# Two weighted sums of routed tokens placed elsewhere in VectorE's step

## The diff under test

In the second step of each of the 16 pairs, `add_first` stands ahead of `gate_end` instead of behind it, and `add_second` stands behind `stats_b` instead of ahead of `merge`. Nothing is added or taken out, and the steps without sums are as before.

```diff
                 elif nxt:
                     gate_start(new)
+                if summed is not None:
+                    add_first(summed)
                 if nxt:
                     gate_end(new)
-                if summed is not None:
-                    add_first(summed)
                 combine(g, 3)
+                merge(g)
+                stats_b(g)
                 if summed is not None:
                     add_second(summed)
-                merge(g)
-                stats_b(g)
```

## The program it belongs to

```python
x = x + gnn0(layernorm(x), adj, nodemask)          # attention over the graph
x = x + ffn0(layernorm(x))                         # gate + 8 dense experts, weighted
x = x + gnn1(layernorm(x), adj)                    # three graph convolutions
x = x + moe(layernorm(x), expert_weights, expert_indices, w1, w2)
# moe: the 2048 tokens are the rows of expert_weights (2048 x 2); for each token
#   out[t] = w[t,0] * y[slot(t,0)] + w[t,1] * y[slot(t,1)]
```

## Baseline

| | before |
|---|---|
| median of 3 runs | 1185.19 us (1184.21 to 1188.05) |
| the profiled execution's own time | 1186.65 us |
| its span in the profile | 1184.5 us |
| PE busy | 1119.9 us (95%) |
| DVE busy | 899.8 us (76%) |
| POOL busy | 634.9 us (54%) |
| ACT busy | 574.4 us (48%) |
| share of PE in the chain that ended last | 74% |
| stage of the sums | about 769 to 1102 us of the span |
| granted TensorE clock in that stage | 1.00 |

### Its profile

The page is one execution under the profiler, slowest core; times in us unless marked ns, Lnnn a source line. Parts: engine busy times, 40 slices in busy tenths (PEclk is TensorE's granted clock), DMA queues, the critical chain, the costliest instruction groups (busy, mean ns, idle before and its releaser), DMA issues.

```text
span 1184.5 us, 28326 instructions
## 1 busy us (share of the span) xinstructions
PE 1119.9 (95%) x7123; PEld 983.4 (83%) x7123; DVE 899.8 (76%) x2584; ACT 574.4 (48%) x1571; POOL 634.9 (54%) x960
## 2 busy tenths in 40 slices
PE   3889995999999979999999999999999999999996
PEld 2666674788888879999999998888888888888885
DVE  6687774888888875777777765888888888888882
ACT  2566663334334456767677673433343333433332
POOL 3353331366666555777767662455555555555432
PEclk8999997999999999999999999999999999999996
DMA  6556654122222216666666652122221222212100
GB/s 168 173 192 216 218 171 162 30 74 73 69 73 73 90 49 203 198 217 218 218 217 198 220 172 77 43 69 69 73 69 62 69 69 73 69 62 69 51 21 20
DMA packets 129952, 137.83 MB, mean 116 GB/s; under 512 B 15773, under 2 KB 121721, under 8 KB 129913
## 3 DMA queue, kind: packets, MB, share of 16 engines
q1 hardware_dynamic: 126840, 128.99, 34.7%
q0 software_dynamic: 3072, 8.39, 2.0%
HBM read 98.02 MB, written 39.32 MB: 116 GB/s over the span
## 4 chain that ended last, share of the span: by engine, by line
PE 74%; DVE 10%; issue 8%; POOL 3%; ACT 2%; DMA 1%; DVEq 1%; SPq 0%; POOLq 0%; ACTq 0%
PE bank L88 20%; PE bank L89 19%; PE bank L90 19%; PE bank L1489 6%; PE bank L1404 2%; DVE msplit L1297 2%; PE bank L1506 2%; DVE msplit L1290 1%; PE bank L1390 1%; PE bank L1471 1%; PE bank L1444 1%; DVE xn L342 1%; DVE even L1192 1%; POOL rstd L335 1%; PE bank L1433 1%
## 5 line engine op out<-in xcount | busy, mean ns | idle before, releaser
L88 PE MATMUL bank<-wsplit,xT_lo 128*128 128x512 f32 x512 | 209.2, 409 | 1.4 <-ACT my L908 1.4
L599 POOL TENSOR_TENSOR aT_lo<-aT,aT_hi 128x256 fp32r<-128x256 f32 x128 | 96.1, 751 | 210.7 <-ACT aT L829 210.7
L89 PE MATMUL bank<-wsplit,xT_hi 128*128 128x512 f32 x512 | 203.2, 397 | 0.0
L90 PE MATMUL bank<-wsplit,xT_hi 128*128 128x512 f32 x512 | 202.2, 395 | 0.0
L824 ACT CAST aT_hi<-bank 128x256 fp32r<-128x256 f32 x192 | 71.5, 373 | 227.6 <-PE bank L1489 226.9
L680 POOL TENSOR_TENSOR h_lo<-hf,h_hi 128x512 fp32r<-128x512 f32 x92 | 159.4, 1759 | 34.6 <-ACT hf L903 34.2
L1192 DVE SCALAR_TENSOR_TENSOR even<-bank,gw,even 128x256 f32<-128x256 f32 x320 | 153.7, 480 | 9.0 <-PE bank L90 2.7
L90 PEld LDWEIGHTS bank<-wsplit,xT_hi 128*128 128x128 f32 x512 | 96.4, 188 | 23.8
L88 PE MATMUL bank<-mT_hi,msplit 128*128 128x256 f32 x368 | 106.5, 289 | 6.5 <-issue 4.6
L88 PE MATMUL bank<-gnn_hi,aT_lo 128*128 128x256 f32 x384 | 110.5, 288 | 1.6 <-POOL aT_lo L599 1.5
L90 PE MATMUL bank<-gnn_hi,aT_hi 128*128 128x256 f32 x384 | 109.3, 285 | 0.0
(11 more groups left out here) (193 smaller groups left out, 3221.0 us busy)
## 6 DMA issues: line engine op xcount, KB each, us to landing
wraw<-in_L_ffn_w_dram SPq DMA_DIRECT2D x46, 1024.0 KB, 5.4
kept<-st SPq DMA_DIRECT2D x64, 192.0 KB, 1.9
xa<-in_x_dram SPq DMA_DIRECT2D x64, 128.0 KB, 2.1
vin<-kept SPq DMA_DIRECT2D x64, 128.0 KB, 2.1
xin<-in_x_dram SPq DMA_DIRECT2D x64, 128.0 KB, 2.2
out_dram<-xo SPq DMA_DIRECT2D x64, 128.0 KB
routed_x<-zeros SPq DMA_DIRECT2D x23, 256.0 KB, 2.2
mx<-routed_x SPq DMA_DIRECT2D x23, 256.0 KB, 2.7
```

The lines of the kernel that those rows point to most:

```text
L88: pe.matmul(out, lhs_lo, rhs_hi, start=first, stop=False)
L89: pe.matmul(out, lhs_hi, rhs_lo, start=False, stop=False)
L90: return pe.matmul(out, lhs_hi, rhs_hi, start=False, stop=last)
L599: nc.gpsimd.tensor_tensor(aT_lo[l][:, :], aT[l][:, :], aT_hi[l][:, :].bitcast(F32), ALU.subtract).then_inc(sem(f"aT{l}_split"), 1)
```

## Forecast, written ahead of the run

The prediction took TensorE to bound the stage, waiting on VectorE behind the sums; both moves together give it about 0.35 us a pair, 16 x 0.35 = 5.6 us, so 1179.6 us, range 1174.8 to 1184.6.

## Measured

The edit saved 0.57% of the run time.

The changed kernel takes 1179.45 us (median; 1176.88 to 1180.53) beside 1184.93 us for the kernel before in the same comparison (1184.21 to 1188.05): the ratio is 0.9943, with a 95% interval of 0.9930 to 0.9955, so it is faster: by 5.5 us between the medians, by 6.8 us (5.3 to 8.3) as the ratio has it. The prediction said 1179.6 us.

A forecast was written before the change was run, and what follows sets the result against it.

The forecast's parts named there:

- What bounds the stage: TensorE, busy almost without a gap; the sums cost it 0.73 us a pair, 11.7 us over 16, the most recoverable.
- That a gain on VectorE reaches TensorE: In the step behind the sums, TensorE waits for VectorE's rows and gate weights; about 0.35 us a pair reaches it.
- The first sum: Moved into VectorE's 0.31 us idle wait for ScalarE; gate's end starts a few tenths later, VectorE gains about 0.3 us.
- The second sum: Leaves the way to the second statistics, overlaps a small part of the idle time before the next step: 0 to 0.3 us.
- The gap of 0.53 us ahead of the next step: VectorE's idle 0.53 us before the next step, taken for the turn of the loop, not a wait on TensorE.
- The other side: Sum's address arithmetic and loop turn in series behind the statistics: next step 0.15 us later, 1187.6 us; slower given 0.05.
- 16 x 0.35 = 5.6 us: Total forecast gain: about 0.35 us a pair reaching TensorE over 16 pairs, giving 1179.6 us.

The follow-up runs named there:

- the kernel that has it behind the loop: Against the changed kernel, two pairs in each turn of VectorE's loop, with the last pair behind the loop; 1180.22 us, 0.9943 of the kernel before.

## Review

### Why the prediction was right

The main cause of the measured outcome is the place of the first weighted sum. Ahead of the gate's end it runs while VectorE waits for ScalarE's exponentials, and what stands behind the gate begins about 0.35 us earlier in each of the 15 pairs of steps in the loop, and 0.2 us earlier in the pair ahead of it. TensorE's loss over the 16 pairs fell from 11.25 to 5.66 us with this sum alone moved, and to 5.37 us with both. With this sum alone moved the kernel took 1179.83 us, 0.9937 of the time before (0.9921 to 0.9954); with the second alone moved it took 1186.70 us, 1.0004 of it (0.9994 to 1.0014); with both, 1179.45 us, 0.9943 (0.9930 to 0.9955). The kernel before had a median of 1184.93 us beside the changed kernel and 1186.97 us beside the other two.

- *What bounds the stage.* The prediction said that TensorE does, that the sums cost it 0.73 us a pair, 11.7 us in all, and that no more could be had. Right: two undisturbed steps take 20.41 us, and 16 pairs took 11.25 us more than that before (the first and the last pair lose less than those in the loop). After the change they take 5.37 us more. So about half was given back.
- *That a gain on VectorE reaches TensorE.* It was taken as one to one, as TensorE waits for the normalized rows and gate weights that VectorE makes at the start of the next step. Right: that start came 0.37 us earlier (4.96 instead of 5.33 us behind the gate's start), and the step behind the sums fell from 10.95 to 10.58 us. TensorE's wait for the rows, 0.24 us, is gone; what is left, about 0.36 us, is for the gate weights: in the changed kernel's trace VectorE ends them at 809.71 us, and TensorE's matmul on them begins at 809.77. Whether VectorE could make them earlier in its step was not tried.
- *The first sum.* Foretold: 0.3 us. Measured: 0.34 us up to the last weighted sum of the experts, 0.37 us up to the next step with this sum alone moved. The sum itself, 0.49 us, is not free: 0.69 us of sum and issue left the way behind the gate, the wait that it fills was 0.31 us, and the gate's end moved back by 0.35 us. That the gate's readers could bear this was foretold, and no loss of TensorE's from it showed.
- *The second sum.* Foretold: 0 to 0.3 us. Measured: nothing in the loop, since 5.33 us became 5.32 us with this sum alone moved (TensorE's loss over the 16 pairs fell by 0.38 us, 0.21 of it in the pair ahead of the loop). It freed the way to the statistics, but they came only 0.26 us earlier, as the sum of the two halves then has to wait for the last weighted sum of the experts; and it took that back behind them, since the sum began 0.25 us behind the last statistics instruction.
- *The gap of 0.53 us ahead of the next step.* The profile put it down to a matmul. The prediction took it for the turn of the loop, and this was right. With two pairs in each turn of VectorE's loop, in the otherwise unchanged kernel, the next step's first instruction began 0.33 us behind the start of the last statistics instruction inside the loop's body and 0.72 to 0.77 us behind it at the turn, and the kernel took 0.9967 of the time before (0.9953 to 0.9980). What the prediction did not see is that the turn counts from the start of the body's last instruction: 0.70 to 0.72 us from the start of a short one (0.18 us long) and 0.70 to 0.72 us from the start of the second sum (0.48 to 0.60 us long), in the kernels with one pair a turn. So the sum's own time was hidden in the turn of the loop, and only the 0.25 us until its start were paid.
- *The other side.* A step that starts 0.15 us later, 1187.6 us in all, was named as the strongest way. With both sums moved it did not come. Its mechanism, issue of the sum and turn of the loop one after the other, was there, at the size that just cancels the earlier statistics. That the 0.25 us come from the sum's address and wait counts, which are computed in the loop, agrees with the pairs outside the loop, where they are constants: in the changed kernel's first pair the sum began 0.10 us behind the start of the last statistics instruction, and 0.11 us in the last pair of the kernel that has it behind the loop. This was not tested apart.

The sum of 16 x 0.35 = 5.6 us stands beside 5.9 us in the stage; the medians differ by 5.5 us, the ratio makes it 6.8 us (5.3 to 8.3). The split is nearly all first sum, where the prediction counted 0.05 of the 0.35 us for the second and left it up to 0.3. So the mechanism was right, and a first sum that earned a little more made up for a second that earned next to nothing. That 1179.45 us came within 0.2 us of the forecast is luck, as the rest of the span alone differs by up to 4.4 us between traces.

The Trainium skill, page "Advanced Engine Details and Errata", section "Control Flow Timing", gives about 51 ns for a branch and 108 ns for a compare and branch. The turn measured here adds about 0.40 us behind the short statistics instruction (0.73 - 0.33; 0.44 at the first turn), so a branch alone does not account for it; no run here splits the rest. What a loop with no turns at all in this stage would give was not tried.

### What to carry to other kernels

Independent work is cheapest where its engine already waits for another one: read the wait's length from the row behind it, and expect the gain to be about that wait, not the length of the work moved (here 0.34 us, for a wait of 0.31 and a sum of 0.49 us). Moving work off the way to one result only to put it ahead of the next thing on the same engine gives nothing, if that next thing decides; count to the instruction that the bounding engine waits for. A gap at the end of a loop's body can carry another engine's name in a profile: compare it with the same place in a body without a turn before working on that engine.

### What the runs showed of the hardware

- The turn of VectorE's loop costs from the start of the body's last instruction: 0.70 to 0.77 us whether that instruction lasts 0.18, 0.48 or 0.60 us. Without a turn the next step's first instruction begins 0.33 us behind the start of the short one and 0.50 us behind the start of the second sum, so a turn adds about 0.4 us to the short one and about 0.2 us to the long one. In the trace of the kernel before this gap has a matmul as its releaser, in the kernel with the first sum alone moved "issue", with the same 0.53 us.
- The second sum lasts 0.48 us in its old place and 0.60 us in its new one, where it overlaps GpSimd's subtraction of two tensors. Wherever it overlaps that subtraction, it ends about 0.3 us behind the subtraction's end: with 0.31 us of the subtraction left when it starts it lasts 0.60 us, with 0.40 us 0.68 (first pair, the second sum alone moved), with 0.62 us 0.90 (first pair of the changed kernel). With the second sum alone moved, that subtraction ends just ahead of it, and it lasts 0.48 us. GpSimd's rows, first of the kernel after (`fo` ran from 806.44 to 807.03), then of the kernel with the second sum alone moved (`fo` began at 807.42):

```profile
806.01 0.74 POOL L599 TENSOR_TENSOR aT_lo<-aT,aT_hi 128x256 fp32r<-128x256 f32 x1 [2.23 <-ACT aT L829]
```

```profile
806.63 0.74 POOL L599 TENSOR_TENSOR aT_lo<-aT,aT_hi 128x256 fp32r<-128x256 f32 x1 [2.25 <-ACT aT L829]
```

The Trainium skill, page "VectorE: DVE Perf Modes", section "Two Vector instructions with no wait between them", names a second read interface to SBUF, shared with GpSimd, through which an instruction with two SBUF inputs reads its second one. The longer sum, 0.60 instead of 0.48 us, agrees with that; that this interface is the cause was not tested apart. At the turn of the loop the longer sum cost nothing, as the next step began 0.72 us behind its start either way.
